# GpSimd's squares of layer two move between two masks, and its output-weight split into the projections

## The diff under test

In layer two the square of head n - 1 is issued directly behind the fourth mask of head n (step 3), ahead of the four unmasked steps 4 to 7, instead of behind its eighth. `prepare_wo`, the twelve steps on the output weights, runs as a block in front of the heads, once the weights of q, k and v are split, and the 1 MB of `Wo` are loaded by the feed-forward's queue of loads instead of by GpSimd after head 1. In layer one (`loads` not empty, not causal) the square stays behind the last step, the weight steps stay where they were, and the first of them has one more wait, on sums that head 16's square has already waited for.

```diff
--- before.py
+++ after.py
@@ -99,6 +99,7 @@
             for kc in range(-(-keys // CH)):
                 self.pairs.append((qt, kc, min(CH, keys - kc * CH), causal and kc == qt // QPC))
         self.masking = [u for u, x in enumerate(self.pairs) if x[3]]
+        self.unmasked = self.steps.index((0, QPC - 1, self.steps[QPC - 1][2])) if causal else len(self.steps) - 1
         self.qc_last = [max(s for s, x in enumerate(self.steps) if x[0] == qc) for qc in range(QC)]
         self.pattern, self.first_pairs, self.copied_after = pattern, first_pairs, copied_after
         self.items = self.projections() + self.heads()
@@ -447,10 +448,11 @@
             def prepare_wo(step):
 
                 k, what = divmod(step, 3)
-                if step == 0:
+                if step > 0:
+                    pool.wait_ge(wo_ready, step)
+                elif loads:
                     pool.wait_ge(loaded, 16 * len(loads))
-                elif step > 0:
-                    pool.wait_ge(wo_ready, step)
+                    pool.wait_ge(summed, HEADS // 2 * S)
                 if what == 0:
                     op = pool.tensor_scalar(wo_stage[:, k, :], wo_stage[:, k, :], norm_w, 1.0 - LAMBDA_INIT, ALU.mult,
                                             ALU.mult)
@@ -460,6 +462,10 @@
                     op = pool.tensor_tensor(wo_split.lo[:, k, :], wo_stage[:, k, :], wo_split.hi[:, k, :], ALU.subtract)
                 op.then_inc(wo_ready, 1)
 
+            if not loads:
+                pool.wait_ge(split_lo, len(jobs))
+                for step in range(3 * KD):
+                    prepare_wo(step)
             for n in range(HEADS):
                 for s in range(S):
                     if diagonal(s):
@@ -468,11 +474,11 @@
                         pool.wait_ge(exped, 2 * (n * S + s + 1))
                         pool.affine_select(out=part, in_=part, compare_op=ALU.is_ge, fill=0.0, base=0,
                                            pattern=[[0, 2], [1, P]], channel_multiplier=-1).then_inc(masked, 1)
-                if n:
-                    square(n - 1)
-                if HEADS // 2 < n <= HEADS // 2 + 3 * KD:
+                    if n and s == L.unmasked:
+                        square(n - 1)
+                if loads and HEADS // 2 < n <= HEADS // 2 + 3 * KD:
                     prepare_wo(n - HEADS // 2 - 1)
-                if n == 1:
+                if loads and n == 1:
                     pool.wait_ge(summed, 2 * S)
                     for dst, src in loads:
                         pool.dma_start(dst, src).then_inc(loaded, 16)
@@ -1402,6 +1408,7 @@
                 width = KD * src.shape[2]
                 qkv1_loads.append((attn[:, w_at:w_at + width].rearrange("p (k n) -> p k n", k=KD), src))
                 w_at += width
+            qkv1_loads.append((wo_stage, by_k(A["L1_attn_Wo_T"])))
             ffn_phase(nc, w_gud, ffn_areas, first_w, d_scale, attn_area, scales, x_tiles, xT, C, qkv1_loads)
         with ExitStack() as layer:
             wo1_hi = layer.enter_context(nc.sbuf_tensor("wo1_hi", [P, KD, D], F32R))
@@ -1411,8 +1418,7 @@
             early_k = early.enter_context(nc.sbuf_tensor("early_k", [P, 1, T], F32R))
             wo = (wo_stage, Split(wo1_hi, wo_area.taken_by("wo_lo1", [P, KD, D], F32R)))
             attention_phase(nc, L1, xT, q_parts[1], k_parts[1], v_sb, attn_area, 2 * H_SIZE, neg_lambda[1][:, 0:1], C,
-                            early_q[:, :, :], early_k[:, :, :], mean_sq, wo, norm_w[:, 1:2],
-                            [(wo_stage, by_k(A["L1_attn_Wo_T"]))])
+                            early_q[:, :, :], early_k[:, :, :], mean_sq, wo, norm_w[:, 1:2], [])
             early.close()
             lin_area = Area(layer, nc, "lin_w", KD * D)
             lin_stage = lin_area.whole[:, :].rearrange("p (k n) -> p k n", k=KD)
```

## The program it belongs to

```python
# layer two, attention (repeats of k and v over heads left out)
scores = jnp.einsum('bhqd,bhkd->bhqk', q, k) * scale
causal = jnp.tril(jnp.ones((tgt, tgt), dtype=bool))
scores = jnp.where(causal, scores, jnp.finfo(scores.dtype).min)
probs = jax.nn.softmax(scores, axis=-1)
attn_out = jnp.einsum('bhqk,bhkd->bhqd', probs, v)
attn1, attn2 = attn_out[:, 0::2], attn_out[:, 1::2]
attn = attn1 - lambda_full * attn2
attn = attn * jax.lax.rsqrt(jnp.mean(attn * attn, axis=-1, keepdims=True) + EPS) * ln_w
attn = attn * (1.0 - LAMBDA_INIT)
attn = attn.transpose(0, 2, 1, 3).reshape(bsz, tgt, EMBED)
return attn @ Wo.T
```

## Where the time went without the edit

| | |
|---|---|
| time before | 2494.23 us, median of 3 (2489.93 to 4612.64) |
| the profiled execution | 2488.43 us, span 2486.7 us |
| TensorE (PE) busy | 2348.2 us, 94% |
| VectorE (DVE) busy | 1622.7 us, 65% |
| ScalarE (ACT) busy | 1215.6 us, 49% |
| GpSimd (POOL) busy | 390.2 us, 16% |
| masks of layer two, L469 | 256, 104.7 us busy, 421 ns each |
| squares of layer two, L439 and L444 (from 1300 us on) | 19.6 and 46.6 us busy, for 32 heads |
| output-weight steps of layer two, L455, L458, L460 | 2.8, 2.5 and 5.1 us busy, 4 of each |

### One profiled run, no edit

How to read it: one execution, slowest core, us unless ns; L and a number is a source line. 1 busy time by engine, 2 the same in 40 slices (tenths; PEclk the granted TensorE clock), 3 DMA queues, 4 the chain that set the end, 5 groups by cost and what they waited for, 6 DMA issues and landing times. The chain is left out here.

```text
span 2486.7 us, 43820 instructions
## 1 busy us (share of the span) xinstructions
PE 2348.2 (94%) x15600; PEld 1333.0 (54%) x15600; DVE 1622.7 (65%) x3725; ACT 1215.6 (49%) x2390; POOL 390.2 (16%) x797
## 2 busy tenths in 40 slices
PE   6999999999999999899999999978999999888989
PEld 5663333333333333478888888856444443333367
DVE  2357888888888887364444444443688887777567
ACT  2126666666666666442222212331466665555634
POOL 3000010000100101320000000000123232222262
PEclk9999999999999999899999999988999999898999
DMA  5663321232222200110000000016412212210011
GB/s 194 160 137 79 64 27 27 33 46 28 27 27 27 27 2 2 31 52 19 10 23 25 25 25 25 1 44 151 90 22 40 41 29 33 40 21 2 2 39 55
DMA packets 58031, 109.11 MB, mean 44 GB/s; under 512 B 11820, under 2 KB 23084, under 8 KB 57832
## 3 DMA queue, kind: packets, MB, share of 16 engines
q1 hardware_dynamic: 56248, 100.25, 19.9%
q0 software_dynamic: 1584, 6.29, 0.7%
HBM read 73.75 MB, written 31.46 MB: 42 GB/s over the span
## 5 line engine op out<-in xcount | busy, mean ns | idle before, releaser
L617 ACT ACTIVATE l_w_hi_prob<-l_p_work 128x512 f32<-128x512 f32 (+3 forms) x1792 | 870.9, 552 | 440.1 <-PE l_p_work L519 417.6
L669 DVE TENSOR_REDUCE l_maxima<-l_p_ring 128x1 f32<-128x512 f32 x1280 | 805.9, 683 | 129.2 <-PE l_p_ring L497 120.1
L539 PE MATMUL l_p_work<-l_w_hi_prob,v_all 128*32 128x512 f32 (+3 forms) x3584 | 817.5, 563 | 51.6 <-POOL l_w_hi_prob L469 51.4
L539 PE MATMUL l_p_work<-l_w_hi_prob,l_ones 128*32 128x512 f32 (+3 forms) x3584 | 817.5, 564 | 0.0
L519 PE MATMUL l_p_work<-xT_all 50*128 50x512 f32 (+3 forms) x1680 | 432.5, 414 | 0.0
L497 PE MATMUL l_p_ring<-xT_all 48*128 48x512 f32 (+3 forms) x1680 | 432.2, 415 | 0.0
L539 PEld LDWEIGHTS l_p_work<-l_w_hi_prob,v_all 128*32 128x32 f32 x3584 | 168.9, 110 | 380.2 <-issue 266.4
L497 PEld LDWEIGHTS l_p_ring<-xT_all 48*128 48x128 f32 x1680 | 219.4, 187 | 234.4 <-DVE l_maxima L669 155.8
L666 DVE CUSTOM_DVE_ANT_0 l_masked_scores<-l_p_ring,l_mask 128x128 bf16<-128x128 f32 (+3 forms) x512 | 241.6, 487 | 118.9 <-PE l_p_ring L497 109.7
L519 PEld LDWEIGHTS l_p_work<-xT_all 50*128 50x128 f32 x1680 | 225.3, 188 | 168.6 <-ACT l_w_hi_prob L617 89.0
L469 POOL TENSOR_SCALAR_AFFINE_SELECT l_w_hi_prob<-l_w_hi_prob 128x256 f32<-128x256 f32 x256 | 104.7, 421 | 528.4 <-ACT l_w_hi_prob L617 528.3
(11 more groups left out here) (155 smaller groups left out, 3210.6 us busy)
## 6 DMA issues: line engine op xcount, KB each, us to landing
xT_all<-q_parts SPq DMA_DIRECT2D x180, 128.0 KB
q_parts<-l_part SPq DMA_DIRECT2D x64, 256.0 KB
xT_all<-k_parts SPq DMA_DIRECT2D x90, 128.0 KB
k_parts<-l_part SPq DMA_DIRECT2D x40, 256.0 KB
xT_all<-k_parts SPq DMA_DIRECT2D x90, 64.0 KB
x<-in_x_T SPq DMA_DIRECT2D x4, 1024.0 KB, 10.9
x<-in_L_attn_x POOLq DMA_DIRECT2D x1, 4096.0 KB, 15.7
ffn_w<-in_L_ffn_gate_w_T SPq DMA_DIRECT2D x8, 512.0 KB, 3.6
```

What stands on the lines that cost most here:

```text
L539: summing = pe.matmul(p_out[r0:r0 + VD, off:CH], lhs, prob[step % PRING][:, sub, off:CH], start=first, stop=final)
L617: act.activation(prob[step % PRING][:, sub, off:CH], p_score[:, at % SCORE_BANKS, off:CH], ACT.Exp, scale=HD ** -0.5).then_inc(exped, 1)
L669: dve.tensor_reduce(to, scores, AX.X, ALU.max).then_inc(freed, 1)
```

## Expected

It took TensorE, waiting for GpSimd's masks, to bound layer two's heads. Early heads 23 us plus late heads 54 us gave 77 us; less 11 us for VectorE waits, 66 us, so 2428 us, range 2411 to 2462.

## Timing with the edit

The kernel now needs 3.1% less time.

| | before | after |
|---|---|---|
| time, median | 2492.08 us | 2415.01 us (2408.33 to 2416.61, 4 runs) |
| ratio | | 0.9689, 95% interval 0.9663 to 0.9714 |
| span of the profiled execution | 2486.7 us | 2413.2 us |
| layer two's first and last mask | 1757.7 and 2364.4 us | 1758.8 and 2290.9 us |
| from the last mask to the end | 122.3 us | 122.3 us |

One of the four runs of the kernel before took 4612.64 us, and the ratio leaves it out.

The account below looks back on a forecast made before the run.

Parts of the forecast that it names:

- stands idle only for GpSimd's mask: Layer two's attention heads, 1560 to 2330 us: TensorE idle 48.5 us in 28 waits for GpSimd's mask of the probabilities.
- late heads getting their clock back: Layer two's late heads: without the stall, granted clock back from 0.91 to 1.00, a head from about 20.3 to 16.7 us.
- it hardly waits: Square behind the fourth mask: GpSimd has several us free there and the attention values come early, so hardly any wait.
- The feared opposite: Square waits for VectorE, holds up the fifth mask, TensorE stalls more than before; about 2510 us, chance of slower 0.02.
- new waits on VectorE: Layer two's heads: VectorE at about 90% busy gives part of the gain back in new waits, 11 us taken off.
- 23 us from seventeen early heads: Layer two's early heads: each falls from 18.03 to 16.7 us without the stall, 23 us in all.
- 54 us from fifteen late ones: Layer two's late heads: each falls from about 20.3 to 16.7 us without stall and lower clock, 54 us in all.
- The weight steps' new place: Weight steps, 10.4 us in sum, go to the projections, where no mask is due; the added load is off the path.

## Looking back

### Why the prediction was right, and where its sum was off

- **What bounded the kernel.** The forecast was that TensorE bounds layer two's heads and stands idle only for GpSimd's mask. The trace after bears it out: with that wait gone TensorE is busy 499.72 of 500 us and nothing else holds it up.
- **Main cause of the 77 us.** GpSimd squared the head before between a head's eighth mask and the next head's first. TensorE waited for that mask 51.4 us in 30 waits, one a head, of 1.34 us where only the square stood in the way, and longer in the twelve heads that also did a weight step there (one of twelve pieces of the preparation of `Wo`). With the square alone moved to the gap behind the fourth mask, and everything else as before, the kernel took 2418.09 us instead of 2492: nearly the whole gain.
- **The clock.** The forecast counted on late heads getting their clock back. It held. Of the 73.5 us by spans, 51.4 are the waits themselves, heads begin 1.1 us later, and the other 23 us are TensorE's clock: before, a stretch of 250 us in the late heads ran at 0.90, a loss of about 25 us; after, it is 1.00. The weight steps lengthened twelve waits to between 1.91 and 2.57 us, and behind eight of these the clock fell to half; it never did behind the waits of 1.34 us. With the weight steps alone moved away the kernel took 2457.78 us with its heads at 1.00, and with the wait stretched to 2.7 us in every head it took 2599.86 us at 0.83. With the weight steps in heads 3 to 14 the loss was in those heads. A longer wait is thus shown to be the cause, but its length alone doesn't settle it: a wait of 1.91 us was followed by half the clock and one of 2.56 us was not, and why stays open.
- **How the two parts share the gain.** Square alone 74 us, weight steps alone 34 us, both 77 us. They don't add up, since either one takes away the same things: the 10.4 us of the weight steps in TensorE's waits, and the clock lost behind the long waits, about 24 us. Beside the moved square the moved weight steps were worth some 3 us, which is not clear of the scatter of the runs.
- **Room for the square.** The forecast was that it hardly waits. It waits 0.68 us for VectorE's write of the head and leaves 4.51 us of idle time ahead of the fifth mask. The feared opposite, that it holds up the fifth mask, is absent.
- **The term that was mis-sized.** The forecast took 11 us off for new waits on VectorE at about 90% busy. VectorE came to 35.30 of 40 us, 88%, as said, and cost nothing: TensorE was busy all 40. Of the 13 us by which 2428 was above the measured 2415.01, this term is 11; the other 2 are the time of before, 2494.23 in three runs and 2492.08 in four.
- **The sum in front of that term.** The forecast had 23 us from seventeen early heads and 54 us from fifteen late ones, 77 us. There are 30 waits and not 32: sixteen early ones, twelve with a weight step and two behind those. The early heads came to 23.6 us, 1.43 us each and some more in head 1, where the start of the load of `Wo` made the wait 2.27 us. The twelve took (2331.62 - 2084.27) / 12 = 20.6 us a head before and 16.6 after, 48 us, where the forecast had 3.6 us for each, 43 us. The last two ran at a granted clock of 1.00 and took 16.8 and 16.3 us already before; they gave 2.7 us, where the forecast put the last three heads at the lower clock, 11 us. Together that is 74.5 us in the profiled executions. That the forecast's 77 is so near is in part luck: a term that was 5 us too low and one that was 8 us too high cancel in part. The shortest weight steps, the casts, last 0.61 us and not 0.69; nothing in the sum hangs on it.
- **The weight steps' new place.** 10.4 us of GpSimd's work from 1653.58 us on, where it was idle; the first mask came 1.1 us later (1758.8 instead of 1757.7 us). That is no sign of a cost: with the weight steps alone moved, to the same place, the first mask came at 1752.6 us, and with the square alone moved at 1759.0 us.

The Trainium skill, "TensorE: Matmul & The Clock Gate", section "HAM oscillation — how this bites in real kernels", describes a loop in which a wait ahead of each group of matmuls sends TensorE back to its slower clock again and again, so that each group starts cold. The run with 2.7 us of wait in every head agrees: 0.50 behind the wait and 1.00 later, in head after head, 3.2 us each on average. The waits of that loop are given as about 3 to 5 us; here 2.7 us was enough.

### What to carry to other kernels

When the engine that bounds a kernel waits once per loop for a helper engine, look at the helper's program order: work that nobody waits for may stand right ahead of work that somebody does, and the helper may have a longer gap a few steps on. Compare the matmuls per stretch at the granted clock as well as the waits, since a microsecond added to a wait can cost two or three more behind it (1.38 us added in every head cost 3.2 us more here). And an engine at 88% that is off the chain is no reason by itself to mark a gain down: ask which of its results would come too late.

### What the runs showed of the hardware that was not expected

- How sharply the cost of a wait turns. Waits of 1.34 us in 29 heads left the granted clock at 1.00; waits of 2.7 us in 30 heads brought it to 0.83 over 680 us. In the kernel before, the waits of 1.34 us left it at 1.00, and behind one of 2.15 us it was half for about 7 us.
- Between these the outcome isn't fixed by the length. Of twelve waits of 1.91 to 2.57 us the clock fell behind eight. The same wait of 2.27 us in head 1 was followed by 1.00 in the kernel before and by half the clock in the kernel whose weight steps were moved to heads 3 to 14.
- TensorE's busy time changes with the clock and is no constant of the work: the same 15600 matmuls were 2348.2 us before and 2324.7 us after.
- VectorE at 88% and ScalarE at 69% (27.77 of 40 us) left no measurable idle time on a TensorE that depends on both.
